# Reordering state products, value products, projection units and two residual adds in the first stage of a hybrid block

### Which function is being tuned?

```python
x = x + mamba(layernorm(x))      # in-projection, causal conv, scan, gate, out-projection
x = x + ffn(layernorm(x))        # both operands rounded to a 6-bit grid in blocks of 32
x = x + attention(layernorm(x))  # 16 heads of 16, causal softmax
x = x + ffn(layernorm(x))

def mamba(x):
    xc, z = split(x @ W_in)
    u = silu(causal_conv(xc, conv_w))            # 4 taps, 512 channels
    dt_raw, B_raw = split(u @ W_x)
    dt = clip(softplus(dt_raw @ W_dt + b_dt), 1e-4, 1.0)
    ub = u * (B_raw @ W_Bp)
    h[t] = h[t-1] * (1 - dt[t]) + ub[t]
    return ((h + D_param * u) * silu(z)) @ W_out
```

### What does the change do?

Only the order of instructions on three engines changes. On TensorE, projection unit 14 goes ahead of the second pair of turnings of the ffn branch and unit 15 right behind it; the turnings of the next sequence follow the ffn products. The first two turnings of the attention branch go between state pairs 0 and 1, and then a value product and a turning stand between the later pairs; the query and key products come at the end. ScalarE's list follows that order. On VectorE, `add1` of units 0 and 1 goes ahead of the last convolution.

```diff
--- before.py
+++ after.py
@@ -671,36 +671,53 @@
                         if front:
                             for u in range(5, 12):
                                 in_proj(s, u)
-                        for half in range(2):
-                            if back:
-                                turn1(s - 1, 2 * half)
-                                turn1(s - 1, 2 * half + 1)
-                            if front:
-                                in_proj(s, 12 + 2 * half)
-                            if back:
-                                ffn1(s - 1, 2 * half)
-                                ffn1(s - 1, 2 * half + 1)
-                            if half == 1 and ahead:
-                                turn0(s + 1, 0)
-                                turn0(s + 1, 1)
-                            if front:
-                                in_proj(s, 13 + 2 * half)
+                        if back:
+                            turn1(s - 1, 0)
+                            turn1(s - 1, 1)
+                        if front:
+                            in_proj(s, 12)
+                        if back:
+                            ffn1(s - 1, 0)
+                            ffn1(s - 1, 1)
+                        if front:
+                            in_proj(s, 13)
+                            in_proj(s, 14)
+                        if back:
+                            turn1(s - 1, 2)
+                            turn1(s - 1, 3)
+                        if front:
+                            in_proj(s, 15)
+                        if back:
+                            ffn1(s - 1, 2)
+                            ffn1(s - 1, 3)
+                        if ahead:
+                            turn0(s + 1, 0)
+                            turn0(s + 1, 1)
                         if front:
                             state_in(s)
                         if ahead:
                             turn0(s + 1, 2)
                             turn0(s + 1, 3)
-                        for u in range(NU):
+
+                        if front:
+                            state_out(s, 0)
+                            state_out(s, 1)
+                        if back:
+                            turn2(s - 1, 0, ahead)
+                            turn2(s - 1, 1, ahead)
+                        for u in range(NU - 1):
                             if front:
-                                state_out(s, 2 * u)
-                                state_out(s, 2 * u + 1)
+                                state_out(s, 2 * u + 2)
+                                state_out(s, 2 * u + 3)
                             if back:
-                                turn2(s - 1, u, ahead)
-                        if back:
-                            for u in range(NU):
+                                values(s - 1, u)
+                                if u + 2 < NU:
+                                    turn2(s - 1, u + 2, ahead)
+                        if back:
+                            qk(s - 1, 0, front)
+                            values(s - 1, NU - 1)
+                            for u in range(1, 5):
                                 qk(s - 1, u, front)
-                                values(s - 1, u)
-                            qk(s - 1, 4, front)
 
                     body(0, late=False, back=False)
                     body(1, late=False)
@@ -828,55 +845,60 @@
                         if ahead:
                             apply(0, s + 1, range(NT))
                         if front:
-                            in_proj_read(s, (13,))
+                            in_proj_read(s, (13, 14))
                         if back:
                             feature_major(1, s - 1, (2, 3))
+                        if front:
+                            in_proj_read(s, (15,))
+                            silu_u(s, 3)
                         if ahead:
                             feature_major(0, s + 1, (0, 1))
                         if front:
-                            silu_u(s, 3)
-                            in_proj_read(s, (14, 15))
                             state_copy(s)
                         if ahead:
-                            feature_major(0, s + 1, (2,))
+                            feature_major(0, s + 1, (2, 3))
                         if front:
                             exp_dt(s, 0)
-                        if ahead:
-                            feature_major(0, s + 1, (3,))
-                        if front:
                             exp_dt(s, 1)
-                        for u in range(NU):
-                            if front and u < NC - 1:
-                                exp_dt(s, 2 * u + 2)
-                            if back:
-                                feature_major(2, s - 1, (u,))
-                            if front and u < NC - 1:
-                                exp_dt(s, 2 * u + 3)
-                        if front:
+                        if back:
+                            feature_major(2, s - 1, (0, 1))
+                        if front:
+                            exp_dt(s, 2)
+                            exp_dt(s, 3)
+                        if back:
+                            v_read(s - 1, 0)
+                            feature_major(2, s - 1, (2,))
+                        if front:
+                            exp_dt(s, 4)
+                            exp_dt(s, 5)
+                        if back:
+                            feature_major(2, s - 1, (3,))
+                            v_read(s - 1, 1)
+                        if front:
+                            exp_dt(s, 6)
+                            exp_dt(s, 7)
                             log_dt(s, 0)
                             decay(s, 0)
                         if back:
+                            v_read(s - 1, 2)
                             qk_hi(s - 1, 0)
-                            v_read(s - 1, 0)
                         if front:
                             log_dt(s, 1)
                             decay(s, 1)
                         if back:
+                            v_read(s - 1, 3)
                             qk_hi(s - 1, 1)
-                            v_read(s - 1, 1)
                             qk_hi(s - 1, 2)
                         if front:
                             log_dt(s, 2)
                             decay(s, 2)
                         if back:
                             qk_mid(s - 1, 0)
-                            v_read(s - 1, 2)
                             qk_hi(s - 1, 3)
                         if front:
                             log_dt(s, 3)
                             decay(s, 3)
                         if back:
-                            v_read(s - 1, 3)
                             qk_hi(s - 1, 4)
 
                     body(0, late=False, back=False)
@@ -1024,11 +1046,14 @@
                             conv(s, 2)
                         if back:
                             quantise(dve, s - 1, "quant1", "applied1_late", TPH, xn, x_q, qs, 1)
+                            add1(s - 1, 0)
+                            add1(s - 1, 1)
                         if front:
                             conv(s, 3)
                         if back:
                             for u in range(NU):
-                                add1(s - 1, u)
+                                if u >= 2:
+                                    add1(s - 1, u)
                                 dve.wait_ge(sem["residual1"], at("residual1", s - 1, u + 1))
                                 stats_of(2, s - 1, (2 * u, 2 * u + 1))
                             norm2(s - 1)
```

More of the change, by code:

```diff
@@ L836, in body @@
                         if front:
-                            silu_u(s, 3)
-                            in_proj_read(s, (14, 15))
                             state_copy(s)
                         if ahead:
-                            feature_major(0, s + 1, (2,))
+                            feature_major(0, s + 1, (2, 3))
                         if front:
                             exp_dt(s, 0)
-                        if ahead:
-                            feature_major(0, s + 1, (3,))
+                            exp_dt(s, 1)
+                        if back:
+                            feature_major(2, s - 1, (0, 1))
                         if front:
-                            exp_dt(s, 1)
-                        for u in range(NU):
-                            if front and u < NC - 1:
-                                exp_dt(s, 2 * u + 2)
-                            if back:
-                                feature_major(2, s - 1, (u,))
-                            if front and u < NC - 1:
-                                exp_dt(s, 2 * u + 3)
-                        if front:
+                            exp_dt(s, 2)
[3 more added lines that the diff above has]
+                            feature_major(2, s - 1, (2,))
+                        if front:
+                            exp_dt(s, 4)
```

(1 more changed line is left out.)

### Where does the old version spend its time?

The page is one execution under the profiler, slowest core; times in us unless marked ns, Lnnn a source line. Parts: engine busy times, 40 slices in busy tenths (PEclk is TensorE's granted clock), DMA queues, the critical chain, the costliest instruction groups (busy, mean ns, idle before and its releaser), DMA issues.

```text
span 3754.4 us, 62316 instructions
## 1 busy us (share of the span) xinstructions
PE 3560.0 (95%) x21960; PEld 1926.7 (51%) x21960; DVE 3205.6 (85%) x5943; ACT 2377.2 (63%) x4226; POOL 354.1 (9%) x524
## 2 busy tenths in 40 slices
PE   6999999999999997799999999999999999999997
PEld 3555555555555554345455455455545545545544
DVE  6899999999999987688888988988888888898884
ACT  5566666666666654276666666766666666676664
POOL 0000000000000000111111111111111111111110
PEclk8999999999999998799999999999999999999999
DMA  2122222222222221644334433443344433444311
GB/s 81 40 90 89 87 80 87 80 79 82 79 79 79 79 80 68 125 73 78 70 68 75 75 78 55 75 86 61 65 83 74 68 74 65 75 75 81 52 30 45
DMA packets 160025, 278.11 MB, mean 74 GB/s; under 512 B 26929, under 2 KB 77297, under 8 KB 151601
## 3 DMA queue, kind: packets, MB, share of 16 engines
q1 hardware_dynamic: 159792, 275.02, 31.9%
HBM read 172.18 MB, written 101.71 MB: 73 GB/s over the span
## 4 chain that ended last, share of the span: by engine, by line
PE 47%; DVE 9%; ACT 3%; issue 1%; DMA 0%; SPq 0%; DVEq 0%
PE ps L1225 12%; PE ps L1186 12%; PE ps L1208 11%; DVE m_part L1512 6%; PE ps L1269 3%; PE ps L1251 3%; PE ps L1190 3%; ACT prob L1411 2%; PE ps L1234 1%; PE ps L209 1%; PE ps L1260 1%; ACT xn_c L1429 1%; DVE xn_c L277 1%; DVE xq_c L272 0%; DVE qs_c L263 0%
## 5 line engine op out<-in xcount | busy, mean ns | idle before, releaser
L1411 ACT ACTIVATE prob<-ps 128x512 f32<-128x512 f32 (+1 forms) x2432 | 1270.5, 581 | 697.0 <-PE ps L1208 587.1
L1512 DVE TENSOR_REDUCE m_part<-ps 128x1 f32<-128x512 f32 (+3 forms) x2432 | 1448.4, 655 | 248.8 <-PE ps L1190 136.2
L1186 PE MATMUL ps<-k_stack,q_stack 96*128 96x512 bf16 (+3 forms) x3072 | 850.7, 331 | 58.7 <-DVE m_part L1512 36.0
L1208 PE MATMUL ps<-q_stack,k_stack 128*128 128x512 bf16 (+3 forms) x3072 | 817.0, 326 | 8.1 <-issue 3.8
L1225 PE MATMUL ps<-prob,v_sb 128*17 128x512 f32 (+3 forms) x6144 | 570.9, 489 | 0.0
L1495 POOL TENSOR_SCALAR_AFFINE_SELECT prob<-prob 128x512 f32<-128x512 f32 x512 | 333.4, 663 | 1842.9 <-ACT prob L1411 1842.9
L1186 PEld LDWEIGHTS ps<-k_stack,q_stack 96*128 96x128 bf16 x3072 | 288.5, 98 | 378.4 <-DVE m_part L1512 229.6
L531 PE MATMUL ps<-xt,w_in_sb 128*128 128x512 f32 x1024 | 463.4, 600 | 10.0 <-PEq L343 6.3
L1208 PEld LDWEIGHTS ps<-q_stack,k_stack 128*128 128x128 bf16 x3072 | 268.6, 97 | 255.6 <-ACT prob L1411 78.4
L1190 PE MATMUL ps<-mask_qk,ident_h 128*128 128x128 bf16 x2048 | 395.3, 221 | 0.0
L531 PEld LDWEIGHTS ps<-xt,w_in_sb 128*128 128x128 f32 x1024 | 190.3, 192 | 230.7 <-issue 212.5
(11 more groups left out here) (143 smaller groups left out, 4307.3 us busy)
## 6 DMA issues: line engine op xcount, KB each, us to landing
parts_dram<-part SPq DMA_DIRECT2D x192, 256.0 KB, 2.1
q_stack<-parts_dram SPq DMA_DIRECT2D x384, 128.0 KB, 4.4
k_stack<-parts_dram SPq DMA_DIRECT2D x384, 128.0 KB, 6.7
v_dram<-v_aug SPq DMA_DIRECT2D x16, 1088.0 KB, 4.2
v_sb<-v_dram SPq DMA_DIRECT2D x16, 1088.0 KB, 6.1
x_ahead<-in_L_attn_a_x SPq DMA_DIRECT2D x16, 1024.0 KB, 5.4
x_res<-in_L_attn_a_x SPq DMA_DIRECT2D x16, 1024.0 KB, 7.4
mid_dram<-x_mid SPq DMA_DIRECT2D x16, 1024.0 KB, 5.0
```

Of the source, the lines that this page charges most:

```text
L1186: last = nc.tensor.matmul(out_cols, q_stack[0:STACK, h, qt * P:(qt + 1) * P], k_stack[0:STACK, h, seg * BANK:seg * BANK + w], start=True, ...
L1208: last = nc.tensor.matmul(ps[:, E_BANK[x % 3], m * w:(m + 1) * w], k_stack[:, h, kb * P:(kb + 1) * P], q_stack[:, h, q0:q0 + w], start=Tru ...
L1411: nc.scalar.activation(prob[:, y % PROBS, j * PACK[i]:(j + 1) * PACK[i], 0:w], ps[:, E_BANK[x % 3], 0:PACK[i] * w].rearrange("p (h q) -> p ...
L1512: nc.vector.tensor_reduce(m_part[:, seg, j:j + heads, qt], src, axis=AX.X, op=ALU.max, negate=True).then_inc(sem["max_read"], 1)
```

### How long did it take before?

| quantity | value |
|---|---|
| median of the timed runs | 3756.23 us |
| profiled execution, its own time | 3756.3 us |
| span of its profile | 3754.4 us |
| TensorE (PE) busy | 3560.0 us, 95% |
| VectorE (DVE) busy | 3205.6 us, 85% |
| ScalarE (ACT) busy | 2377.2 us, 63% |
| mean granted TensorE clock | 0.983 |

### What was predicted before the run?

The prediction took VectorE's round to bound the first-stage loop, where TensorE and VectorE are both nearly full. 1.0 us for each of 15 turns made 15 us, with the attention stage untouched: 3741 us, range 3722 to 3753 us.

### Did it help?

Run time stayed within half a per cent, down by 0.29%.

The median went from 3756.37 us (3753.47 to 3759.09, 12 runs) to 3745.86 us (3743.01 to 3748.29, 12 runs). The ratio is 0.9971, with a 95% interval of 0.9963 to 0.9979: 10.5 us faster. The profiled execution has a span of 3744.0 us at a mean granted clock of 0.983, as before.

The account below looks back on a forecast made before the run.

Parts of the forecast that it names:

- VectorE's round sets the gain, and not TensorE's idle time: First-stage loop: TensorE could give up about 5 us a turn, but VectorE can't follow that far; 1.0 us a turn taken.
- VectorE's normalisation before the state products comes 0.7 us sooner: Ahead of the state products: only some 0.7 us sooner, since VectorE's own adds, statistics and convolution keep their lengths.
- value products between the pairs fill 2.5 us of waiting: TensorE's state products and turnings: of 9.6 us, 7 us is work and 2.5 us waiting, which value products should fill.
- the first scan starts 0.8 to 1 us sooner: VectorE's first scan, already waiting 0.8 us for ScalarE's decay, should start about 0.8 to 1 us sooner.
- 15 turns give the same: First-stage loop: each of the 15 turns that hold both halves gains 1.0 us, 15 us in all.
- The way to the other side: Spaced state products delay last exponential, logarithm, decay and scan 0.5 us a turn: about 3764 us; slower by over 0.2%: 0.12.

### Why was the prediction right, and where it was off?

The main cause of the measured 10.5 us is a sum of two large opposite effects in VectorE's round through the loop of the first stage. The moves ahead of the state products (two residual adds before the last convolution, two projection units around the second turning) bring 38.8 us when they stand alone: the kernel then takes 3718.1 us against 3756.9 us. The state products spaced by value products cost 30.1 us when they stand alone: 3787.0 us. With the full change but the value products put back behind the query and key products, the kernel took 3709.2 us, so those products between the pairs are what costs. The forecast of 3741 us and 1.0 us a turn is close in part by luck: it had the first effect too small and the second only as a rival, and the two errors nearly cancel.

- **That VectorE's round sets the gain, and not TensorE's idle time: right.** The prediction let TensorE give up some 5 us a turn, but took only the 1.0 us that VectorE could follow. The turn became 0.95 us shorter (89.88 to 88.93 us), and TensorE got new waits of 1.67 us at the output projection, as forecast, and of 1.45 us for ScalarE's reads. Its waits for other engines in twelve turns rose from 37.1 to 45.6 us while the kernel got faster. The Trainium skill, "Perfetto Trace Analysis", section "Identifying the Most-Contended Engine", advises to optimise the engine of highest occupancy first, but to judge TensorE's headroom by its weight loads or its arithmetic, since matmul busy time is no good measure of how close a kernel is to roofline. This case agrees: in 106 us of the loop before, matmuls were busy for 102.9 us, weight loads for 60.0 us and VectorE for 98.6 us, and the waits that decided were VectorE's. That does not make TensorE's waits worthless: the fastest kernel, with the value products put back, also had the fewest of them, 10.6 us in twelve turns.
- **That VectorE's normalisation before the state products comes 0.7 us sooner: undersized.** It starts 10.37 us after the second quantisation and not 11.50, 1.1 us sooner, since the adds no longer wait 0.21 and 0.48 us for TensorE and a further 0.4 us goes with the add, statistics and wait alternating less. VectorE's first product comes 2.2 us sooner (16.16 against 18.39 us), for its wait of 1.03 us for the state product is gone too. With the adds put back into the full change the kernel took 3764.3 us, against 3745.9 us; with the adds alone 3729.0 us, and with the projection moves alone 3734.0 us, against 3753.1 us of before.
- **That value products between the pairs fill 2.5 us of waiting: the step that failed.** In the full change TensorE needed 13.2 us from the first state product to the end of the third value product, and 9.1 us for the same stretch without these three products of 1.8 us each. So they filled some 1.4 us of waiting and pushed what stands behind all three back by 4.1 us. VectorE waited 1.87 and 1.48 us for the third and fourth pair, where it had waited 0.27 us and less before, and its way from the first product to the first scan grew from 12.94 to 14.37 us. Without the value products it is 11.25 us. The prediction saw that the last pair sat behind two value products, and used it only to cap the gain; it was a loss of its own, hidden behind a larger gain.
- **That the first scan starts 0.8 to 1 us sooner: right in its size, not in its sum.** It came 0.80 us sooner, 30.53 us after the second quantisation against 31.33, but as 2.2 us won ahead of the first product less 1.4 us lost behind it.
- **That 15 turns give the same: slightly off.** Thirteen turns give 0.95 us each. In the first turn that holds a back half the first scan comes 1.06 us later than before, because TensorE had waited only 0.76 us there for the residual add and reached the ffn products later. The last such turn, without turnings ahead, loses 0.53 us. The lead is 11.3 us at the scan before the last, 10.8 us at the last, and 10.1 us at the start of the attention stage. So 15 us became 10.5 us.
- **The way to the other side**, the spacing delaying exponential, logarithm and scan, was real and four times as large as its price of 0.5 us a turn: with the spacing alone a turn takes 91.95 us against 89.89, 2.1 us more. It did not decide, because the moves brought 2.9 us a turn.

### What carries over to other kernels?

In a loop where two engines are nearly full, split the round of the engine that closes it into stretches between fixed points, and price each part of a change in its own stretch; a net gain of 0.3% can be 1% won and 0.8% lost. Filling a wait of one engine with other work helps only if what comes after that work isn't awaited by the engine that sets the round: here fillers of 1.8 us each hid about a quarter of their length and delayed the next products by the rest. Put the work that the critical engine waits for first; in this case that also left TensorE fewer gaps in the end.

### What did the runs show of the hardware?

A switch of ScalarE's function table stands on the way to the first scan in every turn. ScalarE's timeline of the kernel before:

```profile
700.86 0.61 ACT L728 ACTIVATE xt<-ps 128x512 f32<-128x512 f32 x1
701.48 1.28 ACT L766 ACT_TABLE_LOAD   x1
702.78 1.15 ACT L766 ACTIVATE dt_sb<-dt_sb,one 128x1024 f32<-128x1024 f32 x1
```

The load takes 1.28 us, starts 0.01 us after the copy ends, and the logarithm starts 0.02 us after the load ends. The Trainium skill, "ScalarE: Activation LUTs", section "What ACT_TABLE_LOAD costs", gives 1283 ns for the load and 1380 ns more for draining; this trace agrees with the first and shows no gap for the second: from the end of the copy to the start of the logarithm it is 1.31 us.

The load comes between exponentials (L761) and logarithms (L766) that no other function but an identity separates. The same page of the Trainium skill, section "Table sets: the hidden batching unit", names one set that holds both functions; in this kernel each of the two has a load of its own in every turn. Whether one load could serve both was not tried.

The profiled execution of the moves alone took 3724.0 us at a mean granted clock of 0.980, and the three others of that kernel 3715.1 to 3719.3 us at 0.983. Part of the difference lies in one place of the loop. From 332 to 336 us the granted clock was 0.50, the lower of its two levels (1.2 and 2.4 GHz), while it was 1.00 up to 330 us and again from 338 us. TensorE had just waited 1.11 us for VectorE, as it does in the next turn, where the clock stayed at 1.00; why it fell is open. The third pair of state products took 2.68 us there, and 1.82 us in the next turn. The turn that holds this stretch took 89.39 us on VectorE, the next one 87.03 us, so the fall cost that turn 2.4 us.
